# Two attention stages with the row maxima carried in the turned queries, and one reduction per head in the gated stage

## The diff under test

The rows 48 and 49 of each head's 64 rows are set to one in the keys, once at the start, and stay zero in the queries until the maxima of a sequence are known. Then four transfers, issued by SyncE, carry the high and low parts from m_t into those two rows of q_t, for each of the two row halves; the tensor engine waits for them (m_moved) ahead of head 2, where it waited for the copy to m_t. The two picking matmuls of each head are left out. The turning of the maxima (turn_m, take_m) goes ahead of the turning of the next input. In the gated stage one reduction writes the maxima of three blocks of 128 keys (block_top), and a copy and a minimum of the negated maxima per sequence bring them to the two of before.

```diff
+TOP_ROWS = slice(48, 50)
...
+        block_top = room.sb("block_top", [P, 3, HEADS])
...
+        m_moved = [room.sem(f"m_moved{r}") for r in range(3)]
...
+            def move_tops(s):
+                sp.wait_ge(sem["mt_copied"], s.n + 1)
+                for c in range(2):
+                    for low in range(2):
+                        at, row = ROWS * c + low * HEADS // 2, ROWS * c + TOP_ROWS.start + low
+                        sp.dma_start(q_t[s.slot][row:row + 1, :, :], m_t[s.slot][at:at + HEADS // 2, :])\
+                          .then_inc(m_moved[s.slot], 16)
...
                     load(s)
+                    move_tops(s - 3)
...
+            for n in range(n_seq - 3, n_seq):
+                move_tops(Step(0, n))
...
-                    pick, m = consts["pick"][half, ht // 2, :], m_t[a.slot][half, :]
...
                 if a is not None:
-                    pe.matmul(out_t[:, 0:S], pick, m, start=True, stop=False)
+                    pe.matmul(out_t[:, 0:S], ka[:, 0:P], qa, start=True, stop=not gated)
                 if s is not None:
                     last_s = pe.matmul(wide, q[:, P:S], k[:, :], start=not gated, stop=not gated)
                     if not gated:
                         last_s.then_inc(sem["s_done"], 1)
                 if a is not None:
-                    pe.matmul(late, pick, m[:, from_q], start=False, stop=False)
-                    pe.matmul(out_t[:, 0:S], ka[:, 0:P], qa, start=False, stop=False)
-                    last_t = pe.matmul(late, ka[:, P:S], qa[:, from_q], start=False, stop=not gated)
+                    last_t = pe.matmul(late, ka[:, P:S], qa[:, from_q], start=not gated, stop=not gated)
...
                         if u == 0:
-                            pe.wait_ge(sem["mt_copied"], a.n + 1)
+                            pe.wait_ge(m_moved[a.slot], a.turn * 64 + 64)
...
                     if h == 0:
-                        if do_front:
-                            begin(s + 1, 0, attend, finish)
                         if attend:
                             if not do_scores:
                                 pe.wait_ge(sem["y_taken"], (s - 2).n)
                             turn_m(s - 1)
+                        if do_front:
+                            begin(s + 1, 0, attend, finish)
...
+                if attend:
+                    take_m(s - 1)
                 if do_front:
                     begin(s + 1, 0)
-                if attend:
-                    take_m(s - 1)
...
             def split_max(s):
+                if gated:
+                    dve.tensor_copy(neg_top[:, 0, :], block_top[:, 0, :])
+                    dve.tensor_tensor(neg_top[:, 1, :], block_top[:, 1, :], block_top[:, 2, :], ALU.min)
+                    dve.drain()
...
                 if gated:
-                    dve.tensor_reduce(neg_top[:, 0, h:h + 1], ps_s[h % 2][:, 0:P], AX_X, ALU.max, negate=True)
-                    last = dve.tensor_reduce(neg_top[:, 1, h:h + 1], ps_s[h % 2][:, P:3 * P], AX_X, ALU.max, negate=True)
+                    last = dve.tensor_reduce(block_top[:, :, h:h + 1],
+                                             ps_s[h % 2][:, 0:3 * P].rearrange("p (b c) -> p b c", c=P),
+                                             AX_X, ALU.max, negate=True)
...
+            dve.drain()
+            dve.memset(k_rows[:, :, TOP_ROWS], 1.0)
```

More of the change, by code:

```diff
@@ L461, in _ @@
                 load(Step(0, n))
+                move_tops(Step(0, n - 3))
+            for n in range(n_seq - 3, n_seq):
+                move_tops(Step(0, n))
             next_weights.wait(sp)
```

## The program it belongs to

```python
scores = jnp.einsum('bthd,bshd->bhts', q, k) / np.sqrt(HD)
attn = jax.nn.softmax(scores, axis=-1)      # gated stage: causal mask ahead of it
out = jnp.einsum('bhts,bshd->bthd', attn, v)
```

## Baseline

| what | before |
| --- | --- |
| median of three runs | 3718.71 us (3716.61 to 3720.02) |
| profiled execution, its time and its span | 3719.01 us, 3717.2 us |
| TensorE matmul busy | 3196.6 us (86%) |
| VectorE busy | 2561.0 us (69%) |
| ScalarE busy | 1956.6 us (53%) |
| stretch of the gated stage's turned scores (ps_st) | 222 to 956 us |
| stretch of the unmasked stage's turned scores | 1338 to 1983 us |

### One profiled run, no edit

How to read it: one execution, slowest core, us unless ns; L and a number is a source line. 1 busy time by engine, 2 the same in 40 slices (tenths; PEclk the granted TensorE clock), 3 DMA queues, 4 the chain that set the end, 5 groups by cost and what they waited for, 6 DMA issues and landing times. The chain is left out here.

```text
span 3717.2 us, 100336 instructions
## 1 busy us (share of the span) xinstructions
PE 3196.6 (86%) x35658; PEld 2030.7 (55%) x35677; DVE 2561.0 (69%) x7117; ACT 1956.6 (53%) x4030; POOL 1446.4 (39%) x1540
## 2 busy tenths in 40 slices
PE   6688888888588578989896999999797999999878
PEld 5545555555365345555553666666554566666644
DVE  6767777777434478888885777767455777777667
ACT  4446666665344256666664555555333555555422
POOL 1233333333455433333332445444222544545334
PEclk9879999999699789999997999999998999999989
DMA  2220000000022200000001111111011111111011
GB/s 82 68 79 7 6 6 6 6 6 1 10 79 83 71 8 8 6 7 6 7 2 23 25 29 25 27 28 23 19 44 29 30 23 29 23 29 28 15 44 46
DMA packets 171478, 101.23 MB, mean 27 GB/s; under 512 B 81306, under 2 KB 154572, under 8 KB 171340
## 3 DMA queue, kind: packets, MB, share of 16 engines
q1 hardware_dynamic: 167244, 91.02, 9.5%
q0 software_dynamic: 4096, 8.40, 0.8%
HBM read 34.23 MB, written 20.45 MB: 15 GB/s over the span
## 5 line engine op out<-in xcount | busy, mean ns | idle before, releaser
L2288 POOL TENSOR_TENSOR win_swapped<-win_raw,win_w_sin 128x512 f32<-128x512 f32 x256 | 320.7, 1275 | 681.3 <-DVE win_turned L2279 681.3
L2009 PE MATMUL win_bank<-win_w_w_qkv,win_h_t 128*128 128x512 f32 x768 | 394.2, 637 | 4.0 <-ACT win_raw L2208 2.0
L917 DVE TENSOR_REDUCE mha_neg_top<-mha_ps_s 128x2 f32<-128x512 f32 x512 | 340.7, 686 | 81.3 <-PE mha_ps_s L520 80.1
L733 ACT ACTIVATE gqa_probs<-gqa_ps_st 128x384 f32<-128x384 f32 x512 | 249.5, 495 | 221.4 <-PE gqa_ps_st L535 218.6
L733 ACT ACTIVATE mha_probs<-mha_ps_st 128x512 f32<-128x512 f32 x512 | 290.9, 602 | 128.2 <-PE mha_ps_st L526 127.9
L2297 POOL TENSOR_TENSOR win_turned<-win_turned,win_swapped 128x1024 f32<-128x1024 f32 x128 | 301.6, 2356 | 18.2
L2338 DVE TENSOR_REDUCE win_neg_top<-win_ps_s 128x4 f32<-128x512 f32 x256 | 165.2, 688 | 139.2 <-PE win_ps_s L2032 139.2
L2208 ACT COPY win_raw<-win_bank 128x512 f32<-128x512 f32 x256 | 149.5, 586 | 193.4 <-PE win_bank L2009 178.6
L914 DVE TENSOR_REDUCE gqa_neg_top<-gqa_ps_s 128x1 f32<-128x128 f32 x512 | 146.2, 285 | 137.9 <-PE gqa_ps_s L531 136.6
L915 DVE TENSOR_REDUCE gqa_neg_top<-gqa_ps_s 128x1 f32<-128x256 f32 x512 | 211.5, 413 | 0.0
L2009 PEld LDWEIGHTS win_bank<-win_w_w_qkv,win_h_t 128*128 128x128 f32 x768 | 123.0, 192 | 145.1 <-ACT win_raw L2208 82.1
(11 more groups left out here) (351 smaller groups left out, 9354.8 us busy)
## 6 DMA issues: line engine op xcount, KB each, us to landing
win_v_ext<-win_v_ext SPq DMA_DIRECT2D x64, 260.0 KB, 3.4
win_v_ext<-win_v_ext SPq DMA_DIRECT2D x64, 130.0 KB, 3.3
moe_rows_in<-in_const_zeros SPq DMA_DIRECT2D x20, 256.0 KB
moe_xs<-moe_rows_in SPq DMA_DIRECT2D x20, 256.0 KB
moe_rows_out<-moe_y SPq DMA_DIRECT2D x20, 256.0 KB, 2.3
sha_x_in<-in_x SPq DMA_DIRECT2D x32, 128.0 KB, 2.2
net_x_res<-in_x SPq DMA_DIRECT2D x32, 128.0 KB, 2.3
gqa_x_in<-net_x_res SPq DMA_DIRECT2D x32, 128.0 KB, 2.0
```

The lines of the kernel that those rows point to most:

```text
L733: act.activation(probs[:, (u ^ 1) % 8, 0:n_cols], ps_st[u % 2][:, 0:n_cols], ACT.Exp, scale=scale)\
L917: last = dve.tensor_reduce(neg_top[:, :, h:h + 1], ps_s[h % 2][:, :].rearrange("p (t c) -> p t c", t=TILES), AX_X, ALU.max, negate=True)
L2009: pe.matmul(bank[t][:, :], h_t[:, t * P:(t + 1) * P], w_qkv[:, c, :], start=True, stop=True).then_inc(sem[done], 1)
L2288: pool.tensor_tensor(b[:, :, :, a:a + LD // 2], x[:, :, :, other:other + LD // 2], sin[c][:, :, a:a + LD // 2].unsqueeze(2).broadcast_to(h ...
```

## Expected

The prediction took the tensor engine as the bound of both attention stages. Removed work saves 147 us and stalls at head 2 give 99 to 127 us back, so 20 to 48 us less: 3695 us, range 3630 to 3755.

## Timing with the edit

The edit cost 4.3% of the run time.

The changed kernel takes 3879.24 us (3878.10 to 3880.58) against 3719.05 us (now the median of four runs): a ratio of 1.0429, 95% interval 1.0417 to 1.0441. It is slower by 160 us, where I had forecast 20 to 48 us less; the time lies outside the range. From the first to the last start of its exponentials the gated stage went from 732.8 to 822.5 us, and the unmasked stage from 644.9 to 709.7 us: 154.5 us more in the two stages; the 6 us that are left lie outside these starts.

What follows compares the result with a forecast made beforehand.

Steps and rivals of the forecast that it cites:

- What bounds the stages: Both attention stages: tensor engine busy 359 and 358 of 400 us, vector engine 330 and 299, the next limit when unmasked.
- The gain, forecast as 147 us: Both stages: two picking matmuls fewer per head and one gated reduction save 2.2 and 2.4 us a sequence, over 32 sequences.
- The 0.22 us per unmasked head and the 0.17 us per gated head: Tensor engine time freed per head by removing two picking matmuls, counted for 14 heads: at most 3.1 and 2.4 us.
- the 2.2 taken: Unmasked stage: gain in us per sequence, cut from at most 3.1 because the vector engine then becomes the limit.
- not 2.4: Gated stage: gain in us per sequence, with the second reduction merged and two more small steps for the maxima.
- Where the wait sits: Head 2 must wait until four transfers have landed; everything in order behind it waits too.
- The wait's length: Copy of the turned maxima to the last transfer's landing: 0.1 + 3 x 0.36 + 1.8 = 3.0 us.
- The term of 0.36 us per issue: Issue time of each small transfer on the path to head 2, counted three times in the wait.
- not 1.7 and 1.4: Stalls of head 2 in us, gated and unmasked, beyond its earlier start 1.1 and 1.6 us after the copy.
- The rest of that sum: Wait of head 2: a small transfer lands perhaps 1.8 us after its issue, against 2.0 for a load.
- the upper end of 127: Cost of the stalls at head 2 over 32 sequences, put at 99 to 127 us.
- The strongest way to the other side: Transfers hold the queue 0.47 us, land 2.0 later; stalls reach 2.0 per stage, vector engine caps gain at 1.5: 3725 to 3740.

## Looking back

### Why the prediction was wrong

The main cause is the wait for the transfers that carry the maxima into the queries. Averaged over the steps, head 2, the first of a step's 16 heads that needs them, starts 2.59 us later than before in the gated stage and 2.27 us later in the unmasked one: 155 us over 32 sequences. Half-speed stretches of the tensor engine behind the wait add about 50 us, and shorter heads take back 58; the sum, 147 us, is close to the measured 160, and the first and last sequences are not in these averages. Runs with one part each fit this. With the transfers and the wait alone added to the kernel before, it took 3948.7 against 3720.9 us: 228 us, clock included. With the transfers of the changed kernel off the path and the old order of turns it took 3662.7 us, 58 less than before.

- **What bounds the stages.** The prediction had the tensor engine as the bound, with the vector engine next in the unmasked stage. As busy shares that was right (0.90 against 0.83), but it was the wrong picture for what a saving is worth: the tensor engine also waits, at fixed places between the heads, for copies and maxima that the vector and scalar engines make.
- **The gain, forecast as 147 us, was 58 us.** This step missed by most: 89 of the 184 us between forecast and result. The 0.22 us per unmasked head and the 0.17 us per gated head were right where two heads run back to back (between heads 3 and 4, 0.45 to 0.23 and 0.76 to 0.60 us), but the next wait for the vector or the scalar engine gave it back (between heads 4 and 5 of the unmasked stage, 1.98 to 2.20 us, where the tensor engine needs copies of the values and outputs). Between heads 2 and 16 the unmasked stage won 0.75 us per sequence, not the 2.2 taken, and the gated stage 1.0, not 2.4. The gated stage's single reduction, priced into those 2.4 us, is not measurable alone (with nothing else changed the ratio is 0.9991, 0.9981 to 1.0001).
- **Where the wait sits** was right: head 2, behind which everything stands in order, so the vector engine idles 3.57 us in one gated step.
- **The wait's length, forecast as 3.0 us from the copy's end to head 2, was 3.9 us.** The term of 0.36 us per issue was mis-sized: it was taken from sixteen small weight loads at 0.34 us each, and the four transfers took 0.66 us each. So the stalls were 2.6 us in the gated stage and 2.3 in the unmasked one, not 1.7 and 1.4. A nearer row stood in the trace of the kernel before, the same stage's input load, which holds the queue for 0.49 us:

```profile
594.00 0.49 SPq L444 DMA_DIRECT2D gqa_x_in<-net_x_res  x1
```

- **The rest of that sum held.** What follows the start of the last issue, put at 1.8 us, was about 1.9 us (3.90 - 3 x 0.66 = 1.92). With two transfers of twice the size instead of four the wait fell to 2.7 us and the kernel to 3764 us. By its own stalls of 1.4 and 1.7 us the prediction's cost is 99 us; the upper end of 127 is not worked out in it.
- **The clock was put at nothing.** After the idle time the granted clock fell to 0.50 in many sequences, and the mean in two stretches fell from 1.00 to 0.91 and 0.96. With eight matmuls, whose result is overwritten, ahead of the wait it came back to 0.98 and 1.00, and the kernel took 3842 us: at least 37 us of the loss are the clock's. Steps without half-speed time are shorter than the average step by 1.29 us in the gated stage and 0.29 in the unmasked one, which makes it about 50 us.
- **The new order of turns was priced as a small help, and with the wait in place it is one.** When the wait is added to the kernel before, with the old order, head 2 starts 4.86 and 4.70 us after the turn of the maxima, against 4.60 and 4.59 in the changed kernel: about 12 us over 32 sequences. With nothing waiting for the transfers the new order costs 50 us instead (3712.9 against 3662.7 us), mostly in the gated stage: there the scalar engine now copies the turned next input only after that input's squares, its projection starts 1.70 us after the turn of the maxima (1.06 in the kernel before), and some steps fall to half speed.
- **The strongest way to the other side**, longer issues and a smaller gain giving 3725 to 3740 us, named two of the mechanisms; both went further than it had them (0.66 us per issue, not 0.47, and 0.75 us won in the unmasked stage, not 1.5), and the clock is missing from it.

### What to carry to other kernels

A transfer put between two engines' dependent steps costs its issue times in a row plus its landing, on every step (here 3 x 0.66 + 1.9 us); count the transfers, price them from transfers of the same kind, and ask what the engines behind it can do in the meantime. Work removed from the busiest engine is worth only what the next wait does not take back (here 58 of 147 us): read it from the distance between steps, not from the busy share. An idle gap on the tensor engine can cost a second time, in the clock after it (here about 50 us on top of 155).

### What the runs showed of the hardware

A transfer between rows of on-chip memory, 8 rows of 512 bytes into one row, took 0.66 us to issue from SyncE, and 0.64 us with 16 rows into two, against 0.34 us for each of sixteen small weight loads and 0.49 us for an input load of 128 KB in the kernel before. In the two steps looked at closely the granted clock fell to 0.50 not in the idle time but after it, when the tensor engine had resumed and was busy (after 0.5 us in an unmasked step, after 1 to 1.5 us in a gated one), and stayed low for about three microseconds. In other steps with the same wait (6 of 28 gated and 12 of 28 unmasked ones) it did not fall at all between head 2 and head 16, as in this one of the changed kernel's unmasked stage, where the 16 matmuls after head 2 take 1.07 us:

```profile
1723.12 0.27 PE L532 MATMUL mha_ps_s<-mha_k_t,mha_q_t 64*128 64x256 bf16 x1 [2.01 <-issue]
...
1723.45 1.07 PE L565 MATMUL mha_ps_pv<-mha_probs,mha_v_ext 128*32 128x256 f32 x16
```

After the wait that ended at 1700.37 us the timeline shows the same 16 at 1.78 us, and the granted clock (the number ahead of the last two) falls within them:

```profile
1700.69 1.78 PE L565 MATMUL mha_ps_pv<-mha_probs,mha_v_ext 128*32 128x256 f32 x16
```

```profile
1700.37:1700.90 0.53, 0.53 (x8) 0.27 (x12) 0.10 (x1) 0.00 (x0) 0.00 (x0) 1.00 0.49 168
1700.90:1704.00 3.10, 2.72 (x25) 1.09 (x18) 2.07 (x6) 2.08 (x5) 0.25 (x1) 0.50 0.04 14
```
